# A transformer layer on one core: a planner's costs and order, the layout of the q and k parts, and where the causal mask and some evictions run

## The chip, the cores and the metric

The kernel runs on one NeuronCore of a Trainium2 chip. The metric is the time of one execution on the device in microseconds (us), the median of several runs; lower is better. The engines are TensorE (PE; its weight loads are PEld), VectorE (DVE), ScalarE (ACT), GpSimd (POOL) and SyncE (SP), which here issues nearly all DMAs. Each executes its own queue in order and waits at semaphores.

## The reference, cut to what matters

```python
B, T, C, H = 4, 2048, 256, 16          # head size 16
def attn(x):
    q, k, v = (heads(x @ W.T + b) for W, b in ((Wq, bq), (Wk, bk), (Wv, bv)))
    att = einsum('bhqd,bhkd->bhqk', q, k) / sqrt(C)      # causal
    y = einsum('bhqk,bhkd->bhqd', softmax(where(tril, att, -inf)), v)
    return merge(y) @ Wo.T + bo
def ffn(x):                             # int8 weights, x rounded by row
    scale = max(amax(abs(x), -1), 1e-6) / 127
    return int8(clip(round(x / scale))) @ weight_q.T * scale * weight_scale + bias
x = layernorm(x + attn(x))
out = layernorm(x + ffn(x))
```

## The kernel before

The 8192 tokens are cut into 16 blocks of 512, and the 64 (batch, head) pairs into 16 groups of 4 heads, four groups to a batch of four blocks. Three kinds of work run beside each other on all engines.

**Projection of block n** (16 of them): TensorE transposes x (`xT`), makes q and k in four units (`qk`) and v (`v`). `evict_qk` on VectorE adds the bias into `rest`. ScalarE and GpSimd then split each unit into three bf16 parts that sum to the f32 value: `part0` (ScalarE), `rest` (VectorE for n under 2, else GpSimd), `part1` (ScalarE), `part2` (GpSimd). SyncE stores them in HBM (`store_parts`) and later loads them for a group and a block c of 512 tokens as six stacked products of parts, 96 rows: `stacks`, twelve DMAs, a q and a k row block for each of the six terms.

**Attention of group g.** `sc` makes the scores of a query tile by 512 keys, `take` on VectorE takes their row maximum; on the diagonal a custom instruction adds the mask first (L1024), elsewhere it is a plain reduction (L1021). When a block c of the group is through, `collect` negates the maxima, GpSimd splits them in three (`split`), TensorE transposes them (`rows`), and two small DMAs (`rows_out`, `rows_in`) put them below the q stack as three more rows, so that the second product, `st` (keys by queries, 160 tiles in 40 steps of 4 heads), already has the maximum subtracted. `exp` on ScalarE (L950) fills `probs`, `mask` on GpSimd (L690) clears the upper triangle on the 16 diagonal steps, `pv` (L904) multiplies by v, `evict_out` and `store_y` take the result away after each block. While `st`, `exp` and `pv` of group g run, `sc` and `take` of group g+1 run.

**Final of block m** (after the four groups of its batch): loads of y, x and the denominators; the reciprocal goes out to HBM and comes back spread over the heads (`inv_out`, `inv_in`). On GpSimd `xb` and `mult` (L723), on TensorE the output projection `z`, on VectorE `add_z` and bn statistics, on GpSimd a chain of 14 tiny operations (`mom1`), on ScalarE the normalisation `xn`; then `amax`, `scale`, `inv`, `scaled`, `cap`, the transposes `rT`, `ffn`, `scale_ffn`, `z2`, the second statistics, `mom2`, the second normalisation `out` on ScalarE, and `store`.

The order of every engine's queue is made before the program is built, by the class `Plan`: each task has an engine, a place, a cost, a time after which its result is seen, and needs. `run` goes through a modelled time and gives each free engine the ready task of the lowest place; TensorE may not run more than 2 places ahead of its lowest task. The result only sets the order; what waits are semaphores. `plan_projection`, `plan_final` and the loops behind them give the places: a step of a group is one place, a group 40. The DMAs stand in SyncE's queue in the planned order too, and a wait holds all that is behind it. An `sp` task costs the planner 70 ns. Four PSUM banks are a ring for everything but `st` (three banks of its own) and `pv` (one).

## Time and profile before

| | |
|---|---|
| median of 3 runs | 1885.59 us (1883.4 to 1886.86) |
| the profiled execution, its span | 1889.7 us, 1887.9 us |
| busy: PE, DVE, ACT, POOL | 94%, 85%, 74%, 34% |
| mean granted TensorE clock | 0.97 |
| first exponential of group 0, of group 1 | 63.5 us, 213.6 us |
| first exponential of group 15, last exponential | 1721.2 us, 1823.5 us |

An exponential is one row of L950, and 160 of them are a group; the borders of the groups used below are the first exponential of each, counted off in that way. A busy share is that of the records; TensorE's matmuls overlap, so its share does not tell how full it is. In the timeline each line has a start, a time, the engine, line, operation and tiles, how many operations are merged, and in brackets the idle time ahead and what ended it. Waits for several semaphores are put down to the last.

### The profile page before, as it was taken

What the parts mean: (1) busy time and instruction counts of PE and PEld (TensorE: products, weight loads), DVE (VectorE), ACT (ScalarE), POOL (GpSimd) and SP (SyncE); (2) the same over time, 40 slices, a digit from 0 to 9 for tenths busy, and PEclk for the clock granted to TensorE, in tenths of its full rate; (3) what the DMA queues carried; (4) which work ended last, traced back from release to release, by engine and by line L of the source; (5) the groups of instructions that cost most, each with busy time, mean ns of one, the idle gap of its engine ahead of it and who ended that gap; (6) DMA issues with size and microseconds to landing.
All of it is one profiled execution on the core that took longest, in us unless ns stands there. A gap on an engine that the chain in (4) does not pass through costs nothing. (4 is left out here: it accounts for less than half of the span.)

```text
span 1887.9 us, 72246 instructions
## 1 busy us (share of the span) xinstructions
PE 1774.8 (94%) x29972; PEld 862.4 (46%) x29972; DVE 1601.9 (85%) x4124; ACT 1398.3 (74%) x2997; POOL 637.3 (34%) x1237
## 2 busy tenths in 40 slices
PE   7899999999899999999989999999989999999961
PEld 3334445555344444445444444445534454445421
DVE  4799888889899898889889898989989999999532
ACT  4347877777778788777777787877778777888861
POOL 5412213122335343331334262522232333311454
PEclk9989999999999999999999999999999999999975
DMA  7661413333243342415143351513233251401120
GB/s 228 184 138 63 132 57 89 98 90 101 62 111 113 86 137 70 148 59 122 40 105 101 106 153 41 131 68 98 84 87 86 62 114 39 130 15 38 44 86 29
DMA packets 168310, 176.72 MB, mean 94 GB/s; under 512 B 26992, under 2 KB 135024, under 8 KB 167984
## 3 DMA queue, kind: packets, MB, share of 16 engines
q1 hardware_dynamic: 166888, 171.42, 32.1%
q8 instruction: 237, 3.88, 0.9%
q14 instruction: 89, 0.73, 0.1%
q10 hardware_dynamic: 1096, 0.69, 0.1%
HBM read 103.61 MB, written 68.42 MB: 91 GB/s over the span
## 5 line engine op out<-in xcount | busy, mean ns | idle before, releaser
L950 ACT ACTIVATE probs<-banks 128x512 f32<-128x512 f32 (+3 forms) x2560 | 1194.6, 543 | 345.0 <-PE banks L796 338.2
L1021 DVE TENSOR_REDUCE max_part<-banks 128x1 f32<-128x512 f32 x1536 | 1001.6, 683 | 70.0 <-PE banks L796 64.2
L796 PE MATMUL banks<-q_stack,k_stack 99*32 99x512 bf16 (+3 forms) x10240 | 883.1, 350 | 12.2 <-ACT probs L950 7.0
L796 PE MATMUL banks<-k_stack,q_stack 96*32 96x512 bf16 (+3 forms) x10240 | 880.2, 352 | 9.8 <-DVE max_part L1021 3.6
L904 PE MATMUL banks<-probs,v_group 128*32 128x512 f32 (+3 forms) x5120 | 591.9, 532 | 26.8 <-POOL probs L690 26.1
L1024 DVE CUSTOM_DVE_ANT_0 masked_tile<-banks,causal 128x128 f32<-128x128 f32 (+3 forms) x1024 | 480.8, 483 | 44.3 <-PE banks L796 39.1
L796 PEld LDWEIGHTS banks<-q_stack,k_stack 99*32 99x32 bf16 x10240 | 298.7, 96 | 386.5 <-ACT probs L950 196.3
L796 PEld LDWEIGHTS banks<-k_stack,q_stack 96*32 96x32 bf16 x10240 | 301.7, 97 | 346.1 <-issue 131.9
L690 POOL TENSOR_SCALAR_AFFINE_SELECT probs<-probs 128x512 f32<-128x512 f32 x256 | 162.9, 638 | 723.3 <-ACT probs L950 692.4
L904 PEld LDWEIGHTS banks<-probs,v_group 128*32 128x32 f32 x5120 | 157.3, 110 | 107.8 <-POOL probs L690 38.8
L796 PE MATMUL banks<-xT,wT 128*32 128x512 f32 x1024 | 135.3, 618 | 0.4 <-ACT xT L962 0.4
L678 POOL TENSOR_TENSOR rest<-rest,parts 128x512 f32<-128x512 f32 x56 | 65.1, 1163 | 128.1 <-ACT parts L969 128.1
L683 POOL TENSOR_TENSOR parts<-rest,parts 128x512 bf16<-128x512 f32 x64 | 74.7, 1169 | 75.4 <-ACT parts L973 75.4
L796 PE MATMUL banks<-wT,xT 128*32 128x256 f32 x1152 | 74.6, 384 | 11.1 <-issue 11.1
L1024 DVE DVE_READ_ACCUMULATOR2_ANT max_part<- 128x1 f32 x1024 | 84.3, 82 | 0.0
L1050 DVE TENSOR_SCALAR rest<-banks,bqk 128x512 f32<-128x512 f32 x64 | 47.9, 749 | 39.2 <-PE banks L796 33.0
L985 ACT ACTIVATE z<-z,moment 128x256 f32<-128x256 f32 x112 | 64.4, 603 | 22.4 <-POOL moment L757 22.2
L969 ACT ACTIVATE parts<-rest 128x512 bf16<-128x512 f32 x64 | 40.5, 633 | 39.9 <-DVE rest L1050 39.4
L796 PE MATMUL banks<-wT,yT 128*32 128x256 f32 x896 | 58.5, 379 | 0.8 <-issue 0.5
L796 PEld LDWEIGHTS banks<-wT,xT 128*32 128x32 f32 x1152 | 40.6, 111 | 35.9 <-issue 18.8
L723 POOL TENSOR_TENSOR yT<-yT,inv 128x512 f32<-128x512 f32 x28 | 35.6, 1281 | 52.6 <-DMA yT<-y_scratch 26.3
L973 ACT ACTIVATE parts<-rest 128x512 bf16<-128x512 f32 x64 | 41.6, 650 | 14.4 <-POOL rest L678 7.6
(90 smaller groups left out, 829.8 us busy)
## 6 DMA issues: line engine op xcount, KB each, us to landing
q_stack<-q_parts SPq DMA_DIRECT2D x384, 64.0 KB, 3.0
k_stack<-k_parts SPq DMA_DIRECT2D x384, 64.0 KB, 3.1
v_scratch<-v_pad SPq DMA_DIRECT2D x32, 512.0 KB, 3.6
v_group<-v_scratch SPq DMA_DIRECT2D x64, 256.0 KB, 4.5
y_scratch<-o_sb SPq DMA_DIRECT2D x64, 256.0 KB, 4.3
q_parts<-parts SPq DMA_DIRECT2D x32, 384.0 KB, 3.0
k_parts<-parts SPq DMA_DIRECT2D x32, 384.0 KB, 3.5
x_in<-in_L_attn_x SPq DMA_DIRECT2D x18, 512.0 KB, 4.7
```

What stands on the lines that cost most here:

```text
L678: nc.gpsimd.tensor_tensor(out=rest[:, slot(u)], in0=rest[:, slot(u)], in1=parts[:, u, 0, :], op=ALU.subtract).then_inc(rest_ready, 1)
L683: nc.gpsimd.tensor_tensor(out=parts[:, u, 2, :], in0=rest[:, slot(u)], in1=parts[:, u, 1, :], op=ALU.subtract).then_inc(part2_ready, 1)
L690: nc.gpsimd.affine_select(out=tile, in_=tile, compare_op=ALU.is_ge, fill=0.0, base=0, pattern=[[0, HG], [1, P]], channel_multiplier=-1).th ...
L796: last = nc.tensor.matmul(out[lo:hi], left[:, lo:hi], right, **flags)
L904: last = nc.tensor.matmul(o_ps[h * VW:(h + 1) * VW, off:CH], v_group[g % 2][:, j, h, :], probs[:, s % PSLOTS, h, 0:w], start=(s in FIRST), ...
L950: nc.scalar.activation(probs[:, s % PSLOTS, h, 0:w], st_ps[t % PS_RING][:, 0:w], ACT.Exp, scale=SCALE).then_inc(exps_done, 1)
L969: nc.scalar.activation(parts[:, u, 0, :], rest[:, slot(u)], ACT.Copy).then_inc(part0_ready, 1)
L973: nc.scalar.activation(parts[:, u, 1, :], rest[:, slot(u)], ACT.Copy).then_inc(part1_ready, 1)
L985: nc.scalar.activation(z[s][:, t, :], z[s][:, t, :], ACT.Identity, bias=moment[:, which, 7, t:t + 1], scale=moment[:, which, 4, t:t + 1]). ...
L1021: last = nc.vector.reduce_max(slot, ps, AX_X)
L1024: last = nc.vector.tensor_tensor_reduce(out=masked_tile[:, BANK["sc", g, t], 0:keys], in0=ps[:, 0:keys], in1=causal[:, CH - keys:], scale= ...
L1050: nc.vector.tensor_scalar(rest[:, slot(u)], ring("qk", n, u), bqk[:, u:u + 1], None, ALU.add).then_inc(ring_taken[BANK["qk", n, u]], 1)
```

## The change

1. **The planner's costs.** A DMA issue on SyncE costs 430 ns, times the number of DMAs of the task. In the groups 0 to 14 (`RELAXED`) a task counts as ready only a slack (`SLACK`, 0.3 to 6 us) after its needs. A task that is not urgent is put behind the urgent ones when the last one on that engine was not urgent either (`key`).
2. **Places.** The projections of blocks 4 to 15 are spread over all 160 steps of a batch (`14 + 4.15 k` instead of `1 + 3.7 k`).
3. **Layout.** The rows of q and k within a group are ordered by dimension and then head: the columns of Wq and Wk are permuted where their transposes are copied out of PSUM, and the biases are loaded to match (8 DMAs instead of 2). The parts lie in HBM so that a stack's row is contiguous (4 KB): a stack load has six DMAs instead of twelve, q rows repeated by a stride of 0, and a store of parts has two instead of one.
4. **The mask of groups 0 and 1** is added on TensorE by one more product (identity by mask) into the same bank, so that all takes there are plain reductions.
5. **Evictions.** `evict_qk` of blocks 2 to 5 runs on ScalarE.
6. **The moments** are three tasks each instead of one, so that other tasks can be ordered between them.

```diff
+RUNS = [(0, 3), (3, 2), (5, 1)]
+STEADY = ("st", "pv", "sc")
+URGENT = STEADY + ("exp", "evict_out", "take", "collect", "copy_rows", "mask", "split")
+ISSUE_NS = 430
+SLACK = dict(mult=6000, recip=5000, xb=5000, add_z=1500, z=2500, xn=3000, amax=2000, inv=1500, scaled=2500, cap=2000,
...
+RELAXED = (0, NSTEP * (GROUPS - 1) + 10)
+    def key(self, head, engine, lax):
+        return bool(lax.get(engine)) and head[3][0] not in URGENT, head[0]
...
-                lowest = min(h[0] for h in heads)
+                lowest = min([h[0] for h in heads if h[3][0] in STEADY] or [h[0] for h in heads])
+                    if RELAXED[0] <= place < RELAXED[1]:
+                        ready += SLACK.get(task[0], 0)
-                        if best is None or place < best[0]:
+                        if best is None or self.key(head, engine, lax) < self.key(best, engine, lax):
+                lax[engine] = task[0] not in URGENT
...
-def on_sp(place, dma_ns, task, needs=()):
-    PLAN.add("sp", place, 70, dma_ns, task, needs)
+def on_sp(place, dma_ns, task, needs=(), issues=1):
+    PLAN.add("sp", place, ISSUE_NS * issues, dma_ns, task, needs)
+ACT_EVICTS = (2, 3, 4, 5)
...
-    on_pool(a["mom1"], 3600, ("mom1", m), [("bn1", m, t) for t in range(TPC)])
+    for part in range(3):
+        on_pool(a["mom1"], (1150, 2200, 1100)[part], ("mom1", m, part), [("bn1", m, t) for t in range(TPC)] + (
+            [("mom1", m, part - 1)] if part else []))
...
-    plan_projection(n, [NSTEP * G * b + 1 + (8 * j + k) * 3.7 for k in range(8)])
+    plan_projection(n, [NSTEP * G * b + 14 + (8 * j + k) * 4.15 for k in range(8)])
+ADDED_MASK = (0, 1)
...
-    qk_parts = [nc.dram_tensor(f"{n}_parts", [B * C, NC, PARTS, CH], BF16).ap() for n in "qk"]
+    qk_parts = [nc.dram_tensor(f"{n}_parts", [GROUPS, NC, PARTS, HD, HG, CH], BF16).ap() for n in "qk"]
...
+                for half in range(2):
+                    g = n // NC * G + 2 * (u % CC) + half
+                    sp.dma_start(qk_parts[u // CC][g, n % NC].rearrange("s d h t -> (d h) s t"),
+                                 parts[half * HG * HD:(half + 1) * HG * HD, u]).then_inc(parts_stored[u], 16)
...
-                for term, pair in enumerate(TERMS):
-                    for stack, scratch, part in zip((q_stack, k_stack), qk_parts, pair):
-                        rows = scratch[g * HG * HD:(g + 1) * HG * HD, c, part].rearrange("(h d) t -> d h t", d=HD)
-                        sp.dma_start(stack[term * HD:(term + 1) * HD, g % 2, c], rows
-                                     ).then_inc(stack_loaded[g % 2][c], 16)
+                for first, terms in RUNS:
+                    rows = slice(first * HD, (first + terms) * HD)
+                    q_rows = qk_parts[0][g, c, TERMS[first][0]].unsqueeze(0).broadcast_to([terms, HD, HG, CH])
+                    sp.dma_start(q_stack[rows, g % 2, c], q_rows).then_inc(stack_loaded[g % 2][c], 16)
+                    sp.dma_start(k_stack[rows, g % 2, c], qk_parts[1][g, c, 0:terms].rearrange("s d h t -> (s d) h t")
+                                 ).then_inc(stack_loaded[g % 2][c], 16)
...
+                    added = kc == c and a in ADDED_MASK
...
+                    if added:
+                        last = product(ps[:, i * P:cols], ident16[:], causal16[:], start=False, stop=True)
...
+            def evict_qk(n, u):
...
+                nc.scalar.activation(rest[:, slot(u)], ring("qk", n, u), ACT.Identity, bias=bqk[:, u:u + 1]
+                                     ).then_inc(ring_taken[BANK["qk", n, u]], 1)
...
-                if kc < c:
-                    last = nc.vector.reduce_max(slot, ps, AX_X)
+                if kc < c or g in ADDED_MASK:
+                    last = nc.vector.reduce_max(slot, ps if kc < c else ps[:, 0:keys], AX_X)
```

Three places of the order. First GpSimd late in group 3, before: the multiplication of the second final (`yT0<-yT0,inv0`; `AFFINE_SELECT` on `probs` is a mask).

```order
L707 TENSOR_TENSOR max_split<-max_rest,max_split 128x16
L723 TENSOR_TENSOR yT0<-yT0,inv0 128x512
L690 AFFINE_SELECT probs<-probs 128x4x128
L731 TENSOR_TENSOR moment<-stats 128x4
...
L715 TENSOR_TENSOR xb0<-xb0,bo_all 128x512 x2
L723 TENSOR_TENSOR yT0<-yT0,inv0 128x512
L690 AFFINE_SELECT probs<-probs 128x4x128 x3
```

And now:

```order
L744 AFFINE_SELECT probs<-probs 128x4x128
L806 TENSOR_TENSOR moment<-moment 128x4
...
L744 AFFINE_SELECT probs<-probs 128x4x128 x2
L777 TENSOR_TENSOR yT0<-yT0,inv0 128x512 x2
L769 TENSOR_TENSOR xb0<-xb0,bo_all 128x512 x2
L744 AFFINE_SELECT probs<-probs 128x4x128 x3
```

Both halves of the multiplication stand together, behind masks of the steps that they stood ahead of.

Second VectorE in front, now (it began with masked takes between projections): `max_part0` to `max_part3` are the four blocks c of a group, `v_pad` is the eviction of v, `neg_max` is `collect`.

```order
L1095 TENSOR_REDUCE max_part0<-banks 128x1 x9
L1109 TENSOR_REDUCE neg_max<-max_part0 128x16
L1117 COPY max_rows<-banks 48x128
L1136 TENSOR_TENSOR v_pad<-banks,bv_all 128x32x16 x2
L1095 TENSOR_REDUCE max_part1<-banks 128x1 x32
L1109 TENSOR_REDUCE neg_max<-max_part1 128x16
L1095 TENSOR_REDUCE max_part2<-banks 128x1 x7
```

No eviction of q or k of blocks 2 and 3 (`rest<-banks,bqk`) stands between the takes any more.

Third SyncE behind the last exponential, before (`xT<-y_scratch` and `xT<-inv_scratch` are the loads of y and 1/denominator of the last final, `inv_scratch<-den` is `inv_out`):

```order
L596 DMA den<-y_scratch 128x1x64
L608 DMA xT<-y_scratch 128x1x512 x2
L635 DMA out<-x_in 128x4x256
L619 DMA inv_scratch<-den 128x64
L629 DMA xT<-inv_scratch 128x1x512 x2
```

And now:

```order
L646 DMA den<-y_scratch 128x1x64
L658 DMA xT<-y_scratch 128x1x512 x2
L669 DMA inv_scratch<-den 128x64
L685 DMA out<-x_in 128x4x256
L679 DMA xT<-inv_scratch 128x1x512 x2
```

The denominator's store has moved ahead of the store of outputs. On GpSimd beside it, the last multiplication now stands between the two halves of `z2` of the block before, ahead of its moments.

## Rows read from the trace of the kernel before

**Rows 1.** The page, busy us, share of the span and instructions of each engine.

```profile
PE 1774.8 (94%) x29972; PEld 862.4 (46%) x29972; DVE 1601.9 (85%) x4124; ACT 1398.3 (74%) x2997; POOL 637.3 (34%) x1237
```

**Rows 2.** Timeline of PE in group 4: start, us, engine, line, operation, count.

```profile
556.24 1.03 PE L796 MATMUL banks<-xT,wT 128*32 128x512 f32 x8
557.10 0.39 PE L796 MATMUL banks<-q_stack,k_stack 99*32 99x512 bf16 x4
557.32 0.39 PE L796 MATMUL banks<-k_stack,q_stack 96*32 96x512 bf16 x4
```

**Rows 3.** Stretches between groups: length, busy PE, PEld, DVE, ACT, POOL, clock, DMA, GB/s.

```profile
0.00:63.50 63.50, 53.63 (x566) 24.86 (x570) 29.35 (x67) 22.65 (x38) 31.85 (x35) 0.97 0.76 237
63.50:213.60 150.10, 142.52 (x2149) 60.87 (x2144) 135.16 (x354) 87.36 (x186) 33.45 (x53) 0.92 0.40 105
213.60:320.30 106.70, 106.70 (x1792) 52.17 (x1784) 93.76 (x240) 83.56 (x179) 27.63 (x46) 1.00 0.31 94
...
426.10:532.80 106.70, 100.35 (x1743) 48.03 (x1739) 94.88 (x253) 81.41 (x178) 33.06 (x72) 0.97 0.32 84
532.80:648.20 115.40, 113.97 (x1968) 54.22 (x1964) 104.48 (x267) 89.69 (x192) 44.38 (x93) 1.00 0.34 101
648.20:762.40 114.20, 113.53 (x1984) 54.35 (x1979) 103.89 (x267) 93.19 (x202) 49.59 (x87) 1.00 0.38 106
762.40:869.80 107.40, 106.11 (x1820) 55.95 (x1816) 94.24 (x245) 83.41 (x180) 31.71 (x60) 1.00 0.34 104
```

**Rows 4.** Timeline of all engines late in group 3.

```profile
504.17 1.56 SPq L608 DMA_DIRECT2D yT<-y_scratch  x2
...
511.41 1.26 POOL L723 TENSOR_TENSOR yT<-yT,inv 128x512 f32<-128x512 f32 x1 [8.50 <-DMA yT<-y_scratch]
...
513.32 1.51 PE L904 MATMUL banks<-probs,v_group 128*32 128x384 f32 x8 [4.09 <-POOL probs L690]
...
516.37 1.08 ACT L950 ACTIVATE probs<-banks 128x512 f32<-128x512 f32 x2 [6.11 <-PE banks L796]
```

**Rows 5.** Timeline of DVE up to the first collected maximum of group 1.

```profile
42.12 0.29 DVE L1024 CUSTOM_DVE_ANT_0 masked_tile<-banks,causal 128x128 f32<-128x128 f32 x1 [0.25 <-PE banks L796]
...
63.24 0.68 DVE L1021 TENSOR_REDUCE max_part<-banks 128x1 f32<-128x512 f32 x1
...
132.55 0.75 DVE L1050 TENSOR_SCALAR rest<-banks,bqk 128x512 f32<-128x512 f32 x1 [1.05 <-PE banks L796]
133.22 1.88 DVE L1021 TENSOR_REDUCE max_part<-banks 128x1 f32<-128x512 f32 x3
135.01 0.68 DVE L1024 CUSTOM_DVE_ANT_0 masked_tile<-banks,causal 128x512 f32<-128x512 f32 x1
135.62 0.08 DVE L1024 DVE_READ_ACCUMULATOR2_ANT max_part<- 128x1 f32 x1
135.62 1.88 DVE L1021 TENSOR_REDUCE max_part<-banks 128x1 f32<-128x512 f32 x3
...
163.91 0.17 DVE L1035 TENSOR_REDUCE neg_max<-max_part 128x16 f32<-128x16 f32 x1
```

**Rows 6.** Timeline of POOL in group 15, then SP and POOL behind the last exponential.

```profile
1764.27 1.28 POOL L723 TENSOR_TENSOR xT<-xT 128x512 f32<-128x512 f32 x1 [10.77 <-ACT probs L950]
...
1831.90 0.50 SPq L619 DMA_DIRECT2D inv_scratch<-den  x1
...
1838.03 1.22 SPq L629 DMA_DIRECT2D xT<-inv_scratch  x2
...
1843.46 0.20 POOL L731 TENSOR_TENSOR moment<-stats 128x4 f32<-128x4 f32 x1 [0.87 <-DVE stats L1103]
...
1847.81 1.26 POOL L723 TENSOR_TENSOR xT<-xT 128x512 f32<-128x512 f32 x1
```

**Rows 7.** Chain that ended last, in group 15: start, us, what.

```profile
1756.24 2.26 DMA inv_scratch<-den
...
1759.15 4.98 DMA xT<-inv_scratch
```

**Rows 8.** The page, DMA issues: count, KB each, median us to landing.

```profile
q_stack<-q_parts SPq DMA_DIRECT2D x384, 64.0 KB, 3.0
```

More of the change, by code:

```diff
@@ L161, in run @@
                 if engine == "sp" and result:
-                    dma_free = max(dma_free, now + 1300) + result
+                    dma_free = max(dma_free, now + busy - ISSUE_NS + 1300) + result
                     seen[task] = dma_free + 700
@@ L221, in plan_projection @@
         needs = [("qk", n, u, 1)] + ([("part2", (k - 2) // (2 * CC), UNITS[(k - 2) % (2 * CC)])] if k >= 2 else [])
-        on_dve(place - 1, 560, ("evict_qk", n, u), needs, ("qk", n, u))
+        if n in ACT_EVICTS:
+            on_act(place - 1, CH, ("evict_qk", n, u), needs, ("qk", n, u), 1)
+        else:
+            on_dve(place - 1, 560, ("evict_qk", n, u), needs, ("qk", n, u))
         needs = [("evict_qk", n, u)] + ([("store_parts", n - 1, u)] if n else [])
@@ L253, in plan_final @@
     on_sp(a["load"] + 0.1, 2560, ("load_y", m), [("store_y", G * b + k, c) for k in range(G)] +
-          ([("z2", prev, 1)] if prev is not None else []))
+          ([("z2", prev, 1)] if prev is not None else []), 3)
     on_sp(a["load"] + 0.2, 2560, ("load_xb", m), [("z2", prev, 1)] if prev is not None else [])
@@ L257, in plan_final @@
     on_sp(a["inv_out"], 640, ("inv_out", m), [("recip", m)])
-    on_sp(a["inv_in"], 2560, ("inv_in", m), [("inv_out", m)] + ([("cap", prev)] if prev is not None else []))
+    on_sp(a["inv_in"], 2560, ("inv_in", m), [("inv_out", m)] + ([("cap", prev)] if prev is not None else []),
+          3)
     for w in range(2):
@@ L285, in plan_final @@
         on_pool(a["z2"] + w, 1190, ("z2", m, w), [("scale_ffn", m, w), ("xnb", m, w)])
-    on_pool(a["mom2"], 3600, ("mom2", m), [("bn2", m, t) for t in range(TPC)])
+    for part in range(3):
+        on_pool(a["mom2"], (1150, 2200, 1100)[part], ("mom2", m, part), [("bn2", m, t) for t in range(TPC)] + (
+            [("mom2", m, part - 1)] if part else []))
     on_sp(a["store"], 2560, ("store", m), [("out", m, t) for t in range(TPC)])
@@ L316 @@
         needs = [("stacks", g, c)] if t == 0 or MAXT[t - 1][0] != c else []
-        on_pe(places[t], cols * 0.4167 + 3, ("sc", g, t), needs, ("sc", g, t))
-        on_dve(places[t], cols * 1.043 + 65, ("take", g, t), [("sc", g, t)], ("sc", g, t))
+        diagonal = kc == c
+        on_pe(places[t], cols * 0.4167 + 3 + 56 * (diagonal and g in ADDED_MASK), ("sc", g, t), needs, ("sc", g, t))
+        on_dve(places[t], cols * 1.043 + (150 if diagonal and g not in ADDED_MASK else 65), ("take", g, t),
+               [("sc", g, t)], ("sc", g, t))
         if t in MAX_END:
@@ L353 @@
             needs = [("rows_in", g, c)] if s in FIRST and h == 0 else []
+            if t == 0:
+                needs += [("w", 3), ("w", 4)]
             if t >= PS_RING:
@@ L515, in ring, with by_head, by_dimension @@
             return ring_ps[BANK[entry]]
+        def by_head(row):
+            return row.rearrange("p (x h d) -> p x d h", h=HG, d=HD)
+        def by_dimension(m):
+            return wT[:, m].rearrange("p i (x d h) -> p (i x) d h", h=HG, d=HD)
         def tokens(array, n):
@@ L658, in _ @@
         def _(pool):
-            for tile, value in ((ident, 0.0), (ident16, 0.0), (causal, 0.0)):
+            for tile, value in ((ident, 0.0), (ident16, 0.0), (causal, 0.0), (causal16, 0.0)):
                 nc.gpsimd.memset(tile[:], value).then_inc(const_fill, 1)
-            pool.wait_ge(const_fill, 3)
+            pool.wait_ge(const_fill, 4)
             for tile in (ident, ident16):
@@ L724, in mult, with moments @@
                                         ).then_inc(yT_ready, 1)
-            def moments(m, which):
+            def moments(m, which, part):
                 turn, chain = 10 * m, moment_chain[which]
@@ L729, in moments @@
                 diff, both, mean, var, rstd, square, rate, shift = (moment[:, which, f] for f in range(8))
-                pool.wait_ge(stats_ready[which], TPC * (m + 1))
-                nc.gpsimd.tensor_tensor(out=diff, in0=mean_e, in1=mean_o, op=ALU.subtract)
-                nc.gpsimd.tensor_tensor(out=both, in0=m2_e, in1=m2_o, op=ALU.add)
-                nc.gpsimd.tensor_tensor(out=mean, in0=mean_e, in1=mean_o, op=ALU.add).then_inc(chain, 1)
-                pool.wait_ge(chain, turn + 1)
@@ L735, in moments @@
-                nc.gpsimd.tensor_tensor(out=square, in0=diff, in1=diff, op=ALU.mult).then_inc(chain, 1)
-                pool.wait_ge(chain, turn + 2)
-                nc.gpsimd.tensor_scalar(square, square, C / 4.0, None, ALU.mult).then_inc(chain, 1)
-                pool.wait_ge(chain, turn + 3)
-                nc.gpsimd.tensor_tensor(out=var, in0=both, in1=square, op=ALU.add).then_inc(chain, 1)
-                pool.wait_ge(chain, turn + 4)
-                nc.gpsimd.tensor_scalar(var, var, 1.0 / C, LN_EPS, ALU.mult, ALU.add).then_inc(chain, 1)
@@ L742, in moments @@
-                pool.wait_ge(chain, turn + 5)
-                nc.gpsimd.tensor_tensor(out=rate, in0=var, in1=minus_half[:], op=ALU.pow)
-                nc.gpsimd.tensor_scalar(mean, mean, -0.5, None, ALU.mult).then_inc(chain, 1)
-                pool.wait_ge(chain, turn + 6)
-                nc.gpsimd.tensor_tensor(out=square, in0=rate, in1=rate, op=ALU.mult).then_inc(chain, 1)
-                pool.wait_ge(chain, turn + 7)
-                nc.gpsimd.tensor_tensor(out=square, in0=square, in1=var, op=ALU.mult).then_inc(chain, 1)
```

96 lines of the change are left out of this document (67 added, 29 removed).

## The prediction

> **What bounds the kernel now.** The page comes first: TensorE is busy 94% of the span, VectorE 85%, ScalarE 74% [rows 1]. That the busy share of TensorE is no measure of a full TensorE shows in the timeline: a four-matmul product of 512 columns starts every 0.22 us though each lasts 0.40, and one f32 product of the projection takes 0.86 for its eight [rows 2]. By these cadences one group of four heads needs 29.0 us each for the scores that feed the maximum (`sc`), for the transposed scores (`st`) and for the product with v (`pv`), 87.0 in all; a projection block needs 11.1 (12 x 0.86 plus transposes), a final block 4.7. So I read the second view, the stretches from the first exponential of one group to that of the next, and set against each the need of the TensorE products that the order puts there:
>
> - group 3: 106.7 us taken, 91.9 needed, 14.7 lost
> - groups 4, 5, 6: 115.4, 114.2, 107.4 taken, 109.0, 109.0, 102.2 needed, 6.4, 5.2, 5.3 lost [rows 3]
>
> Groups 7 to 10 repeat 3 to 6 within 0.6 us, and 11 repeats 3. Group 3 is the one with no projection in it, and yet it takes as long as group 6 with one. VectorE is busy 94.9 of its 106.7 us, 104.5 of 115.4 in group 4. In the steady part TensorE and VectorE are both nearly full, and what is lost on top is waiting of one for the other.
>
> The extra loss of group 3 can be seen singly. SyncE issues twelve stack loads at 0.43 to 0.47 us each, and the load of yT of the next final stands behind them, issued at 504.17. GpSimd, which executes in order, sits at the multiplication by 1/denominator until 511.41 (8.50 us idle), so the causal mask behind it comes late, `pv` starts at 513.32 after 4.09 us, and ScalarE has waited 6.11 us at 516.37 [rows 4]. TensorE's granted clock for that stretch is 0.97 instead of 1.00 [rows 3]. The same stall stands in groups 7 and 11.
>
> In front, up to the first exponential of group 1 at 213.6 us, 162 us of TensorE work take 213.6 us. VectorE is the limit there: it is busy 135.2 of 150.1 us [rows 3]. The first maximum is taken at 42.12; the second set begins at 63.24, and from there 96 reductions at 0.60 us and 64 masked ones at 0.41 in the mean, 83.6 us, bring the first collected maximum of group 1 only at 163.91, 100.7 us later [rows 5]. Of the other 17 us some 4.0 are six q and k evictions (0.67 each, 132.55 to 133.22 [rows 5]), 2 are v evictions and collections, and 11 are idle.
>
> At the end there are two things. In group 15 the mask of a diagonal tile stands behind a multiplication whose transfer is not in (10.77 us idle [rows 6]). And the last final's 1/denominator is stored at 1831.90 behind a store of outputs, so that its load back is issued at 1838.03, 6.1 us later [rows 6], where a block before needed 2.26 [rows 7]; the last multiplication then starts at 1847.81 behind a chain of moments [rows 6].
>
> **The change, part by part.** The sum is made against the profiled execution, 1889.7 us with its span of 1887.9; it lies 4.1 us above the median of 1885.59, so what comes off is taken off the median.
>
> *Front: -13.* Evictions of q and k of blocks 2 to 5 go to ScalarE. Six of them lay in the stretch above, 4.0 us off VectorE; ScalarE, busy 87.4 of 150.1 us [rows 3], takes them. The stack load has 6 issues instead of 12, the maxima of c = 0 stand together instead of between pieces of a projection, and the order now counts an issue at 0.43 us. I take the first maximum at 40 and the second set at 62.5 (0.7 gained): the projection of block 2 now comes after the first set, so little is won before it. Of the 11 idle us I take 8 as gone, since the waits at 79 to 98 us come from projections that stand between the maxima, and those now come after the second set. 0.7 + 4.0 + 8 is 13. Bounds: 3, if only evictions less a wait go; 22, if all the idle time and the earlier start come through.
>
> *Mask added on TensorE in groups 0 and 1: 0.* 128 products of 128 columns, 0.053 us each, are 6.8 us of TensorE. On VectorE nothing comes back: after a masked tile the next operation starts 0.61 us later (135.01 to 135.62), after a plain reduction 0.60, and the read of the accumulator lies under the next operation [rows 5]. In group 0 the cost lies under VectorE's limit; in group 1 it stands in the need below.
>
> *Groups 1 and 2: -4.6.* The order puts the projections over the whole of each batch's four groups, so the need falls from 103.0 to 101.4 and from 102.2 to 99.2. VectorE, from which the evictions of blocks 4 and 5 are gone, covers that.
>
> *Groups 3 to 11: -17.* The needs of a batch (3 to 6) become 101.1, 105.4, 105.2, 100.5, in sum 412.2 as before. The group without a projection is gone, and so is the stall: on GpSimd the multiplication of the second final now comes after the three masks that it held up. I take 5.6 us lost in each, the mean of groups 4 to 6: 434.6 for a batch instead of 443.7, 9.1 less, twice, and 106.7 instead of 105.9 for group 11. VectorE's 397.5 us a batch (94.9, 104.5, 103.9, 94.2 [rows 3]) leave room: 99.4 of 108.7 a group. Bounds: 3.7 lost in each, as in groups 1 and 2 (106.7 for a need of 103.0 [rows 3]), gives another 17; the 7.9 that groups 3 to 6 lose now (31.6 / 4) gives 21 back. The moments in three pieces let a mask pass; they are part of this term, since their 4.3 us (1843.46 to 1847.81 [rows 6]) are one of the things a mask waits for.
>
> *Groups 12 to 14: 0.* The need goes from 275.9 to 277.4; VectorE remains full.
>
> *Group 15: -5.* Both masks that stood behind a multiplication with a transfer outstanding now stand ahead of it. I take 5, half of the 10.8 that GpSimd idled at the first of them.
>
> *Behind the last exponential: -5.* The denominator's store goes ahead of the output store: back at about 1834 instead of 1838. The multiplication moves ahead of half of the sum before it and of the moments: 1841.7 instead of 1847.81, 6.1 less, and a piece of the other moments (1.1) gets between. What is late next is the same chain of products, moments and normalisation as before; the normalisations stay as they were.
>
> Sum: 13 + 4.6 + 17 + 0 + 5 + 5 = 45: 1844.7 for such an execution, 1841 by the median.
>
> **The rivals.**
>
> *The planner's slack does more.* All eleven middle groups lose 3.7: 17 more, 1824. For it: masks and multiplications are now ordered with 6 us in hand, and ScalarE no longer gets four or more operations in a row that are not exponentials. Against: groups 4 to 6 are as full on VectorE afterwards.
>
> *Only the ends come.* If the waiting of TensorE and VectorE for each other is what the whole batch costs, however projections are spread, 443.7 stays: 13 + 10 of the 45 remain, and 1863 comes out. For it: VectorE at 88 to 91% of each stretch [rows 3].
>
> *It gets slower: the q loads become long.* The new q load reads one block of 16 rows three (or two) times over, as a repeated outer dimension, 192 and 128 KB (before, every stack load was one of 64 KB [rows 8]). If a transfer is shared out by that outer dimension, three and two of the 16 DMA engines carry 64 KB each. The first stretch moves 237 GB/s at a share of 0.76 [rows 3], 19.5 GB/s an engine, so each takes 3.4 us and both 6.7, where a whole stack load of 768 KB, over all 16, takes 2.5. The nearest row is the load of 1/denominator, with eight outer repeats and 512 KB: 4.98 us [rows 7], the 3.4 of 64 KB an engine and some 1.6 of latency. What is queued behind it on SyncE (rows of maxima, yT, 1/denominator) is 4.2 us later; if such a transfer holds a mask once for each of the 60 loads of groups 1 to 15, 250 us; it decides from eleven (45 / 4.2). With one in each of 14 groups: 59 us, 1841 + 59 = 1900. Against: four loads a group stand some 10 us apart, and the rows of maxima are ready half a group early. The Trainium skill (DMA: Bandwidth & Descriptors, Rules for kernel authors) says just this: a leading zero-stride broadcast of c copies confines a DMA to at most c engines. The 4.98 us agree with eight engines. In the front I have counted the longer landing: 40, not 38.
>
> *It does nothing.* Gains of the front used up by waits in the middle: 1885.
>
> **How the numbers follow.** Forecast 0.53, more slack 0.14, only the ends 0.17, slower 0.10, nothing 0.06. About 0.2% (4 us) is what a measurement here can tell from no change. Faster 0.84, within 0.2% 0.06, slower 0.10. The range reaches down past the rival with more slack to where the front also gives its upper bound and the end a little more (1824 - 9 - 7 = 1808), and up past the case of only the ends, most of the way to that case with the front's lower bound (1863 + 10 = 1873, cut to 1870): 1808 to 1870. Above it lie the slower rival, the one of no change and little else. All these cases but those two have the same sign.
>
> **What would show it.** The first exponential of group 1 at about 200 us instead of 213.6, and the first collected maximum of group 1 at 151. Groups 3 to 6 alike, 105 to 111 us, with no wait of 8 us on GpSimd for yT. The clock at 1.00 in all of groups 1 to 11. ScalarE's last exponential some 40 us earlier, and 59 to 60 us behind it to the end instead of 64. I am wrong if the q loads land over 6 us after issue and GpSimd or TensorE is shown waiting for them, or if the batch still takes 443 us.

## The result: 11 us less instead of 45

The changed kernel takes 1874.17 us in the median (1871.77 to 1877.92, 5 runs), the kernel before 1885.59: a ratio of 0.9941, 95% interval 0.9923 to 0.9959. The profiled execution took 1873.15, its span is 1871.3. The sign is as forecast, the size is a quarter, and the time lies above the range.

The view of the stretches between groups, of the changed kernel (length; busy time of PE, PEld, DVE, ACT, POOL; granted clock; DMA share; GB/s), against [rows 3]:

```profile
0.00:65.34 65.34, 50.06 (x586) 24.74 (x590) 26.06 (x44) 25.15 (x42) 31.49 (x36) 0.95 0.77 216
65.34:212.16 146.82, 142.00 (x2510) 67.77 (x2503) 129.14 (x250) 90.11 (x191) 33.13 (x52) 0.94 0.38 104
212.16:316.94 104.78, 104.64 (x1856) 57.68 (x1848) 90.24 (x220) 82.98 (x179) 22.67 (x41) 1.00 0.32 92
...
419.88:525.81 105.93, 105.29 (x1845) 48.98 (x1841) 96.17 (x248) 83.88 (x181) 33.63 (x61) 1.00 0.35 94
525.81:641.72 115.91, 113.73 (x1928) 51.52 (x1922) 104.33 (x272) 87.70 (x192) 48.19 (x95) 1.00 0.37 101
641.72:753.90 112.18, 110.57 (x1916) 54.97 (x1908) 102.06 (x263) 90.38 (x197) 45.84 (x94) 1.00 0.36 104
753.90:859.67 105.77, 105.19 (x1821) 58.57 (x1821) 95.51 (x250) 84.56 (x181) 31.47 (x59) 1.00 0.36 98
...
1404.90:1511.13 106.23, 103.54 (x1817) 47.48 (x1813) 98.07 (x261) 82.14 (x181) 39.01 (x87) 1.00 0.33 90
1511.13:1615.74 104.61, 99.75 (x1732) 44.86 (x1728) 96.13 (x254) 82.91 (x182) 34.40 (x83) 1.00 0.26 73
1615.74:1713.83 98.09, 96.22 (x1699) 42.89 (x1694) 93.48 (x251) 79.28 (x175) 27.01 (x55) 1.00 0.19 56
1713.83:1811.65 97.82, 90.85 (x1548) 42.44 (x1540) 60.95 (x135) 85.16 (x187) 47.15 (x97) 1.00 0.20 64
1811.65:1871.30 59.65, 12.89 (x200) 7.63 (x200) 14.84 (x31) 16.94 (x32) 30.26 (x73) 0.55 0.15 50
```

The borders are again the first exponentials of the groups. With the same borders of before, each term of the sum has its measured size:

| stretch | before | after | forecast | found |
|---|---|---|---|---|
| up to group 1 | 213.6 | 212.2 | -13 | -1.4 |
| groups 1, 2 | 212.5 | 207.7 | -4.6 | -4.8 |
| groups 3 to 11 | 994.9 | 985.0 | -17 | -9.9 |
| groups 12 to 14 | 300.2 | 308.9 | 0 | +8.8 |
| group 15 | 102.3 | 97.8 | -5 | -4.5 |
| behind the last exponential | 64.4 | 59.7 | -5 | -4.8 |

The sum found is -16.6, the difference of the two spans; some 5 of it are where the two profiled executions lie about their medians (4.1 us above before, 1.0 below now); by the medians the gain is 11.4. Three terms hold within half a microsecond, three miss, all to the same side.

**Front.** VectorE's timeline of the changed kernel, against [rows 5], and what VectorE waited for from 63 to 214 us (total, times, longest):

```profile
41.52 2.67 DVE L1095 TENSOR_REDUCE max_part<-banks 128x1 f32<-128x128 f32 x7 [3.46 <-PE banks L853]
...
58.95 0.69 DVE L1136 TENSOR_TENSOR v_pad<-banks,bv_all 128x512 f32<-128x512 f32 x1 [1.03 <-PE banks L853]
65.97 16.02 DVE L1095 TENSOR_REDUCE max_part<-banks 128x1 f32<-128x512 f32 x32 [6.33 <-PE banks L853]
...
158.74 0.17 DVE L1109 TENSOR_REDUCE neg_max<-max_part 128x16 f32<-128x16 f32 x1
...
DVE max_part L1095 <- PE banks L853: 22.2, 29, 6.3
```

The first maximum comes at 41.5 (forecast 40), the second set begins at 66.0 (62.5) and ends at 158.7 (151); from there to the first exponential of group 1 it takes 53.4 us, where before it took 49.7. VectorE has lost its six evictions; its takes now wait 22.2 us for scores in the whole stretch from 63 to 214 us, before 9.1. The largest of these waits, 6.3, lies ahead of the second set. From the first reduction of that set to the collected maximum (length, busy times, clock, DMA as above), before and now:

```profile
63.24:163.91 100.67, 93.09 (x1302) 35.91 (x1302) 91.16 (x240) 49.28 (x106) 26.20 (x38) 0.88 0.46 117
```

```profile
65.97:158.74 92.77, 87.95 (x1516) 37.44 (x1508) 86.09 (x168) 47.69 (x101) 19.31 (x32) 0.91 0.44 123
```

So in the set VectorE has 5.1 us less to do, and idles 6.7 us instead of 9.5.

**SyncE.** The timeline of SP at the head of group 4, and the page's landing time of the v loads (KB, median us):

```profile
536.86 0.42 SPq L638 DMA_DIRECT2D y_scratch<-o_sb  x1
537.33 9.87 SPq L633 DMA_DIRECT2D v_group<-v_scratch  x4
547.24 2.52 SPq L570 DMA_DIRECT2D max_scratch<-max_rows  x1
...
v_group<-v_scratch SPq DMA_DIRECT2D x64, 256.0 KB, 8.7
```

The four issues behind the stack loads take 9.87 us (2.26 in group 4 of before), and the loads land 8.7 us after issue (4.5 before). The page gives no landing for stack loads; from the records of the semaphores that DMAs raise, their last piece lands 8.7 us after the last issue in the median of 64 loads, 3.2 before.

**Middle and end.** GpSimd late in group 3 and in group 4, then SP and POOL behind the last exponential (against [rows 4, 6]):

```profile
516.89 0.63 POOL L744 TENSOR_SCALAR_AFFINE_SELECT probs<-probs 128x512 f32<-128x512 f32 x1 [8.84 <-ACT probs L1013]
...
541.27 2.51 POOL L777 TENSOR_TENSOR yT<-yT,inv 128x512 f32<-128x512 f32 x2 [1.74 <-DMA yT<-y_scratch]
...
1819.22 0.33 SPq L669 DMA_DIRECT2D inv_scratch<-den  x1
...
1822.53 1.22 SPq L679 DMA_DIRECT2D xT<-inv_scratch  x2
...
1829.12 2.48 POOL L777 TENSOR_TENSOR xT<-xT 128x512 f32<-128x512 f32 x2
```

The multiplication waits 1.74 us where it waited 8.50, and the mask beside it waits for its exponential alone. The load of 1/denominator is issued 10.9 us behind the last exponential (1822.53 - 1811.65) instead of 14.6, the last multiplications start 6.9 us earlier against that mark (17.5 instead of 24.3).

### The profile page after: what moved, and what is told of

The parts are those of the page before. It is cut to its first block and busy times, and to the rows that moved or that the text cites. A ratio compares the mean times of both kernels' runs of the same rounds, so it can differ in the third digit from the quotient of the medians.

```text
span 1871.3 us, 72704 instructions
## 1 busy us (share of the span) xinstructions
PE 1777.4 (95%) x30484; PEld 860.4 (46%) x30484; DVE 1593.3 (85%) x3980; ACT 1403.7 (75%) x3013; POOL 639.6 (34%) x1239
## 5 line engine op out<-in xcount | busy, mean ns | idle before, releaser
L1095 DVE TENSOR_REDUCE max_part<-banks 128x1 f32<-128x512 f32 (+3 forms) x1664 | 1048.6, 667 | 95.7 <-PE banks L853 90.1
L853 PE MATMUL banks<-k_stack,q_stack 96*32 96x512 bf16 (+3 forms) x10240 | 864.3, 351 | 11.2 <-DVE max_part L1095 5.1
L853 PE MATMUL banks<-q_stack,k_stack 99*32 99x512 bf16 (+3 forms) x10240 | 849.6, 349 | 18.4 <-ACT probs L1013 13.1
L1098 DVE CUSTOM_DVE_ANT_0 masked_tile<-banks,causal 128x128 f32<-128x128 f32 (+3 forms) x896 | 422.2, 481 | 56.2 <-PE banks L853 52.4
L1098 DVE DVE_READ_ACCUMULATOR2_ANT max_part<- 128x1 f32 x896 | 72.7, 81 | 0.0
L853 PEld LDWEIGHTS banks<-xT,wT 128*32 128x32 f32 x1024 | 32.5, 112 | 42.8 <-issue 31.3
L1047 ACT ACTIVATE parts<-rest 128x512 bf16<-128x512 f32 x64 | 40.9, 639 | 13.4 <-DVE rest L1129 9.9
L1177 DVE BATCH_NORM_STATS2 stats<-z 128x6 f32<-128x256 f32 x112 | 45.9, 417 | 5.1 <-POOL z L834 4.9
L825 POOL TENSOR_TENSOR xb<-z,fbias_all 128x512 f32<-128x512 f32 x28 | 35.3, 1280 | 36.3 <-ACT z L1059 36.1
```

Source lines behind the costliest of these rows:

```text
L825: nc.gpsimd.tensor_tensor(out=xb[s][:, half], in0=z[s][:, half], in1=over_tiles(fbias_all, 2), op=ALU.add).then_inc(xnb_ready, 1)
L853: last = nc.tensor.matmul(out[lo:hi], left[:, lo:hi], right, **flags)
L1047: nc.scalar.activation(parts[:, u, 1, :], rest[:, slot(u)], ACT.Copy).then_inc(part1_ready, 1)
L1095: last = nc.vector.reduce_max(slot, ps if kc < c else ps[:, 0:keys], AX_X)
L1098: last = nc.vector.tensor_tensor_reduce(out=masked_tile[:, BANK["sc", g, t], 0:keys], in0=ps[:, 0:keys], in1=causal[:, CH - keys:], scale= ...
L1177: nc.vector.bn_stats(stats[:, which, t, :], z[s][:, t, :]).then_inc(stats_ready[which], 1)
```

## The experiments

They are numbered, and the next section names them as [run 1] and so on. Unless said otherwise each is the changed kernel with the edit shown. A ratio is that to the kernel before, with its 95% interval; the changed kernel has 0.9941.

**1. The q loads.** The waits of the issues and the late landings point to them.

```diff
-q_rows = qk_parts[0][g, c, TERMS[first][0]].unsqueeze(0).broadcast_to([terms, HD, HG, CH])
-sp.dma_start(q_stack[rows, g % 2, c], q_rows).then_inc(stack_loaded[g % 2][c], 16)
+for term in range(first, first + terms):
+    sp.dma_start(q_stack[term * HD:(term + 1) * HD, g % 2, c], qk_parts[0][g, c, TERMS[first][0]]
+                 ).then_inc(stack_loaded[g % 2][c], 16)
```

> The changed kernel with each q row block of a stack loaded by a DMA of its own (six q DMAs of 64 KB instead of three with repeats of 3, 2 and 1; the k loads and the planner's costs, and so the order, as they are). Theory A (the repeated q loads run on three and two DMA engines and so land late): a stack load lands about 4 us after its last issue instead of 8.7 (median), the first maximum of the kernel comes at 37 to 39 us instead of 41.5, SyncE's four v_group issues no longer take 9.87 us in group 4, and the kernel takes 3 to 7 us less than the changed one, a ratio to the kernel before of about 0.991. Theory B (the late landing is hidden but for the first load): the first maximum comes earlier and the time stays within 2 us, ratio 0.994.

0.9884 (0.9855 to 0.9913), span 1866.1. VectorE's timeline in front, SP's at the head of group 4, and the v loads of the page:

```profile
38.78 2.68 DVE L1096 TENSOR_REDUCE max_part<-banks 128x1 f32<-128x128 f32 x7 [0.55 <-PE banks L854]
...
60.84 2.42 DVE L1096 TENSOR_REDUCE max_part<-banks 128x1 f32<-128x512 f32 x5 [4.92 <-PE banks L854]
...
533.30 2.89 SPq L634 DMA_DIRECT2D v_group<-v_scratch  x4
...
v_group<-v_scratch SPq DMA_DIRECT2D x64, 256.0 KB, 4.7
```

Theory A holds: the first set begins 2.7 us earlier, the second 5.1, the first exponential of group 1 comes at 208.7 instead of 212.2. Three more issues for each load, and yet it lands 3.2 us after the last of them instead of 8.7. The other gain is in group 13, 102.2 us instead of 104.6. There, in the changed kernel, VectorE waits 1.98 us at `add_z` for a store of outputs that is late:

```profile
1519.51 0.69 DVE L1150 TENSOR_TENSOR z<-banks,xb 128x512 f32<-128x512 f32 x1 [1.98 <-DMA out<-z]
```

That wait is gone. Groups 1 to 12 keep their lengths within 0.2 us: there the late landings were hidden, as the prediction's counter-argument had it.

**2. What the planner holds TensorE back by.** The changed order puts two `st` in a row 53 times in groups 4 and 8 (13 times in group 4 before), and TensorE loses 10.5 us to its need there.

```diff
-lowest = min([h[0] for h in heads if h[3][0] in STEADY] or [h[0] for h in heads])
+lowest = min(h[0] for h in heads)
```

> The changed kernel with one line of the planner as before: the lowest place that holds TensorE back is again that of any of its tasks, not of st, pv and sc alone. Theory A (TensorE loses time where the order puts two st products in a row, since the second waits for ScalarE's exponential): the order has some 25 such pairs in groups 4 and 8 instead of 53 and 38 to 42 in groups 12 to 14 instead of 49 to 54; groups 4 and 8 lose about 6 us each to TensorE's need instead of 10.5, groups 12 to 14 together some 6 less than their 31.5; about 1860 us, ratio 0.987. Theory B (those groups lose time because VectorE is full there, the pairs only follow from it): losses stay at 10.5, ratio 0.994.

1.0275 (1.0251 to 1.0299), a span of 1936.6, 65 us longer than the changed kernel's, which neither theory had. Groups 3, 4 and 5 lose 12.3, 13.7 and 20.5 us to their need, though group 4 has half the pairs. In group 5 TensorE waits, in its own queue, for a step of a final (`r` is what `cap` writes):

```profile
PE banks L851 <- DVE r L1195: 8.2, 2, 4.3
```

The line is a part of the change that the prediction did not price. The likely reason, which these 8.2 us show only in part: steps that the slack makes late are the lowest place, and hold back the scores.

**3. The mask on TensorE, off.** `ADDED_MASK = ()`.

> The changed kernel with no mask added on TensorE (groups 0 and 1 are masked on VectorE as all others). Theory A (from about 100 us on TensorE is the limit of the front, so its 6.8 us of mask products are paid): VectorE's second set of maxima stays as long, but the way from the first collected maximum of group 1 to its first exponential takes 49 to 50 us instead of 53.4; first exponential of group 1 at 207 to 209 us instead of 212.2, ratio 0.991 to 0.992. Theory B (VectorE is the limit and masked takes are dearer): first exponential at 212 or later, ratio 0.994 or above.

0.9911 (0.9886 to 0.9936). From the first collected maximum to the first exponential of group 1 it takes 50.2 us as theory A says, but the maximum itself comes at 160.7, 1.9 later, and the exponential at 210.8. Kernels that leave the order in front as it is (7, 14 and 15 below) put it at 211.2 to 213.3, so the 1.3 us lies within their spread. The mask costs TensorE 3 us behind the maxima and gives VectorE 2 ahead of them.

**4. The spread alone, in the kernel before.**

```diff
-    plan_projection(n, [NSTEP * G * b + 1 + (8 * j + k) * 3.7 for k in range(8)])
+    plan_projection(n, [NSTEP * G * b + 14 + (8 * j + k) * 4.15 for k in range(8)])
```

> The kernel before with the places of the projections alone changed (14 + 4.15 k). Theory A (the spread makes the gain of groups 3 to 11): groups 3, 7 and 11 lose 5 to 6 us each instead of 14 to 15, the needs of the other groups fall by 2 to 4 us, a batch takes 435 to 440 us instead of 444, ratio 0.994 to 0.990. Theory B (the stall on GpSimd comes from the order of masks and multiplications, which the planner's costs make): the stall of about 8 us stays in one group of a batch, ratio 0.998 to 1.002.

1.0034 (1.0018 to 1.0049). Groups 3 to 6 take 448.5 us instead of 443.7. The group without a projection is gone, the stall isn't. The stretch of group 3, then GpSimd's timeline and TensorE's waits in groups 3 to 6:

```profile
418.01:532.34 114.33, 108.97 (x1871) 51.86 (x1867) 99.49 (x259) 85.84 (x186) 42.27 (x80) 0.97 0.37 101
...
511.48 1.26 POOL L723 TENSOR_TENSOR yT<-yT,inv 128x512 f32<-128x512 f32 x1 [9.18 <-DMA yT<-y_scratch]
...
PE banks L904 <- POOL probs L690: 7.7, 4, 4.8
```

In front the spread alone brings 3.2 us (first exponential of group 1 at 210.4), more than the whole change does there: four pieces of the projections of blocks 4 and 5 leave that stretch, 4.7 us of TensorE's need. It also takes the four evictions of block 4 from among the takes ahead of the first collected maximum (before they stood there at 132.55, 139.98, 149.86 and 160.21 us; in this run the first comes at 163.34, behind that maximum at 160.55).

**5. The slack off.** `RELAXED = (0, 0)`.

> The changed kernel with the planner's slack off (RELAXED empty), its other rules and costs as they are. The spread of projections alone took 448.5 us for groups 3 to 6 (the changed kernel 439.8, the kernel before 443.7). Theory A (the slack is what orders masks ahead of multiplications whose transfer is late): without it a stall of 4 to 8 us on GpSimd is back in groups 3 to 6, the batch takes 446 to 455 us, ratio 1.00 to 1.01. Theory B (the order of urgent before not urgent, or the other costs, do it): the batch stays within 3 us of 439.8, and groups 12 to 14 fall back from 309 us towards the 300 of before, ratio 0.990 to 0.994.

0.9989 (0.9975 to 1.0003). Groups 3 to 6 take 449.8 us, groups 7 to 10 444.8; GpSimd's waits in group 3:

```profile
POOL yT L777 <- DMA yT<-y_scratch: 7.2, 1, 7.2
POOL yT L777 <- DMA inv<-inv_scratch: 6.3, 1, 6.3
```

Theory A: the slack makes the gain of the middle, 10.0 and 5.5 us a batch, and nearly the whole gain of the kernel hangs on it. Groups 12 to 14 are 303.6 us long without it.

**6. Evictions back on VectorE.** `ACT_EVICTS = ()`.

> The changed kernel with evict_qk of blocks 2 to 5 back on VectorE. Theory A (my term: each eviction taken off VectorE's queue in front is 0.67 us of the end): first collected maximum of group 1 some 5 us later than 158.7, first exponential of group 1 at 216 to 217. Theory B (VectorE waits for TensorE in front, so an eviction fits in its idle time): first exponential at 211 to 213 as now, ratio 0.994; then the evictions on ScalarE brought nothing.

0.9946 (0.9927 to 0.9965). The first exponential of group 1 comes at 214.3, the first collected maximum at 160.8, both 2.1 later: between the theories. The view of the second set, and VectorE's waits from 63 to 214 us:

```profile
65.80:160.82 95.02, 88.39 (x1506) 37.75 (x1502) 88.27 (x172) 45.10 (x97) 18.97 (x32) 0.91 0.42 118
...
DVE max_part L1095 <- PE banks L853: 11.0, 23, 1.3
DVE rest L1124 <- PE banks L853: 7.6, 3, 4.8
```

Of the evictions that come back only three stand within the second set (at 83.67, 85.61 and 92.35 us), since the spread keeps those of block 4 behind it, as in run 4. VectorE is 2.2 us busier in the set, idles as long as in the changed kernel (6.8 and 6.7 us), and the set is 2.3 us longer. What stands in the set comes through, then, as theory A has it; it is three evictions and not six. That the waits of takes fall from 22.2 us to 11.0 is in large part another label: the wait ahead of the set, 6.3 us, now stands at an eviction (4.8 of the 7.6). Against the 211.2 to 213.3 of the kernels named in run 3, the evictions are worth 1.0 to 3.1 us of the first exponential.

**7, 8. Slack for groups 0 to 11 only; the urgent rule off.** `RELAXED = (0, NSTEP * (GROUPS - 4))`; `lax[engine] = False`.

> The changed kernel with the slack for groups 0 to 11 only. Theory A (the slack is too long where no projection and fewer finals compete, so that steps of the finals are pushed late and together): groups 12 to 14 take 300 to 303 us instead of 308.9, ratio 0.989 to 0.991. Theory B (the rule of urgent before not urgent, or the places, does that): 307 to 311, ratio 0.994.

> The changed kernel without the rule that a task that is not urgent goes behind the urgent ones after another such. Theory A (the rule spreads the final's work between exponentials and takes, and makes the gain of groups 3 to 11): a batch takes 444 to 450 us instead of 439.8, ratio 0.998 to 1.003. Theory B (the rule splits the chain of a final and makes it late): groups 4, 8 and 12 to 14 get 2 to 4 us shorter each, ratio 0.985 to 0.990. If neither, 0.994.

0.9948 (0.9930 to 0.9967) and 0.9927 (0.9909 to 0.9945). The first makes group 12 longer (114.7 us) and 13 and 14 shorter (197.1 instead of 202.7): the border costs more than it gives. The second changes a batch from 439.8 to 442.2 and groups 12 to 14 from 308.9 to 305.3: neither theory, a little of both.

**9, 10. Less work on VectorE, more on TensorE.** `ACT_EVICTS = tuple(range(2, 16))`; `ADDED_MASK = tuple(range(16))`.

> The changed kernel with evict_qk of blocks 6 to 15 on ScalarE too. Theory A (VectorE is the limit of groups 3 to 11: their lengths are its busy time plus 10 to 12 us each): about 14 evictions of 0.67 to 0.74 us less on VectorE in groups 3 to 6, so that the batch takes 428 to 433 us instead of 439.8, the same for groups 7 to 10; ratio 0.980 to 0.986. Theory B (TensorE's need and the waiting for ScalarE's exponentials set the length): the batch stays at 438 to 444, since ScalarE gets the work, ratio 0.993 to 0.998.

> The changed kernel with the causal mask added on TensorE in all groups: 64 products of 128 columns more in each of groups 2 to 15, 3.4 us of TensorE, with plain reductions on VectorE that free it for the same time as the masked ones. Theory A (VectorE is the limit): groups 3 to 14 keep their lengths within 1 us each, only group 2, which TensorE limits, gets 2 to 4 us longer; ratio 0.995 to 0.999. Theory B (TensorE is the limit, the rest is waiting on top of its need): 3 us more in each of groups 2 to 14, 40 us, ratio 1.012 to 1.018. Theory C (the reads of the accumulator, 0.08 us each, do cost VectorE time): 3 to 5 us less in each of groups 3 to 11, ratio 0.975 to 0.985.

0.9927 (0.9903 to 0.9951) and 1.0017 (1.0003 to 1.0030). The sums of groups 3 to 6, of the first and of the second:

```profile
sum 440.24, PE 434.87 PEld 208.97 DVE 389.87 ACT 354.02 POOL 159.92; mean PE 108.72 PEld 52.24 DVE 97.47 ACT 88.50 POOL 39.98
```

```profile
sum 446.58, PE 444.70 PEld 228.51 DVE 394.41 ACT 348.26 POOL 160.04; mean PE 111.17 PEld 57.13 DVE 98.60 ACT 87.07 POOL 40.01
```

Eight us less of VectorE (398.1 to 389.9) leave the batch where it was, 440.2 against 439.8: VectorE, for all its 90 to 91%, does not limit a batch alone. ScalarE has the work instead (354.0 us against 346.5), and the run does not tell whether it took over as a limit; in group 4 it takes only 0.6 us off VectorE (103.7 instead of 104.3). In the second run TensorE's need, 13.6 us more, costs 6.8, with 3.7 us less for VectorE and an order of its own: TensorE is the limit in part, and the waiting on top of its need shrinks as the need grows (group 4: 114.1 us with 107.5 needed, against 115.9 with 105.4).

**11, 12. Against pairs of `st`; and with single q loads.** The second is the edit of 1 and this rule.

```diff
-        return bool(lax.get(engine)) and head[3][0] not in URGENT, head[0]
+        return bool(lax.get(engine)) and head[3][0] not in URGENT, engine == "pe" and head[3][0] == "st" and lax.get("last") == "st", head[0]
```

> The changed kernel with one more rule in the planner: TensorE takes no second st in a row while another product is ready. The order then has 26 pairs of st in groups 4 and 8 instead of 53, and 38, 30, 22 in groups 12 to 14 instead of 52, 54, 49. Theory A (the short waits of TensorE at st, 6.2 us in group 4 and 18.6 in groups 12 to 14, come from pairs of st that outrun ScalarE's exponential): they fall by half, groups 4 and 8 take 112 to 113 us instead of 115.9, groups 12 to 14 together 302 to 305 instead of 308.9; ratio 0.984 to 0.990. Theory B (the pairs only show that sc is held up by VectorE; TensorE then waits at sc instead): lengths as in the changed kernel within 1 us, ratio 0.993 to 0.996.

> The kernel of the rule against pairs of st, and with each q row block loaded by a DMA of its own. If both gains stand by themselves: the 5 to 6 us of the q loads (3.5 in front, 2.4 in group 13) beside whatever the rule gives: ratio 0.979 to 0.986 by theory A, 0.988 to 0.990 by theory B. If the late loads were part of the waits in group 13 that the rule meets, the sum is 2 us smaller.

0.9996 (0.9986 to 1.0005) and 0.9980 (0.9969 to 0.9992). Group 4 has half the pairs and still loses 10.2 us; the rest of the kernel gets worse. The theory of the pairs falls. The q loads bring 2.6 us of span beside it (1886.0 to 1883.4), in front.

**13 to 16. What was left.** 13 is 1 and 3 together; 14 sets the planner's cost of a masked take back from 150 to 65; 15 switches the urgent rule off from group 12 on (`and head[0] < NSTEP * (GROUPS - 4)` in `key`); 16 is 1, 3 and 15 together.

> The changed kernel with each q row block loaded by a DMA of its own and no mask added on TensorE. Alone, the first brought the first exponential of group 1 from 212.2 to 208.7, the second to 210.8. Theory A (two separate costs of the front): both together 206.5 to 208, span about 1863 to 1865, ratio 0.986 to 0.988. Theory B (one hides the other): 208.5 or later, ratio 0.989 to 0.990.

> The changed kernel with the planner's cost of a masked take as before (65 ns on top of its columns instead of 150; a cost, not an operation). Theory A (the longer cost makes the order hold back sc in diagonal steps and so the losses of groups 4 and 8): groups 4 and 8 lose 6 to 8 us instead of 10.5, a batch takes 434 to 437 instead of 439.8, ratio 0.988 to 0.991. Theory B (it doesn't matter): 438 to 441, ratio 0.994. Theory C (the true cost is nearer 150, and without it masks and takes collide again): 443 or more, ratio 0.997 or above.

> The changed kernel with the rule that puts tasks that are not urgent behind urgent ones for groups 0 to 11 only. Theory A (the rule costs groups 12 to 15 their 4 us, as its removal everywhere suggests: 402.7 us for groups 12 to 15 instead of 406.7): groups 12 to 15 take 402 to 404, batches as now, ratio 0.991 to 0.993. Theory B (the gain there came from what groups 8 to 11 handed on): 405 to 408, ratio 0.994.

> Three things taken out of the changed kernel at once: the repeats in the q loads, the mask on TensorE, the urgent rule in groups 12 to 15. If they add: first exponential of group 1 at 207, groups 12 to 15 at 401 to 404, some 1859 to 1862 of span, ratio 0.983 to 0.986. If the rule brings nothing: ratio 0.987.

0.9893 (0.9875 to 0.9911), 0.9914 (0.9895 to 0.9933), 0.9913 (0.9896 to 0.9931), 0.9884 (0.9864 to 0.9904). In 13 the first exponential of group 1 is at 208.4, as with the q loads alone (208.7): nearer to theory B. The mask's two effects cancel: without it the second set takes 96.6 us instead of 94.3, and the way behind it 50.1 instead of 53.5. In 14 groups 4 and 8 lose 8.6 and 8.8 us instead of 10.5, group 5 0.6 more, and the batch takes 438.5: mostly theory B. In 15 groups 12 to 15 take 404.2 us instead of 406.7: 2.5 of the 4.3 that they are longer than before. 16 is the shortest span, 1863.9, first exponential of group 1 at 207.9 and groups 12 to 15 at 403.1. It and 1 are the best here, by a per cent and a bit better than the kernel before; between the two the runs don't decide.

## Why the prediction missed, by its own steps

**Front, forecast -13, found -1.4.** I had a second set that begins at 62.5 and takes 88.5 us, and an unchanged way of 49.7 behind it; found are 66.0, 92.8 and 53.4. Three steps failed. The start was to come 0.7 us earlier and came 2.7 later; single q loads take 5.1 of that back [run 1]. Of the idle time in the set 8 us were to go, and 2.8 went (9.5 to 6.7), while VectorE's busy time there fell by 5.1, more than the 4.0 of the six evictions: the term that failed is the idle time, not the evictions. And the way behind it, which I kept, got 3.7 longer.

Most of that last piece is the mask on TensorE. It was put at 0 because "on VectorE nothing comes back" and because TensorE's share lay under VectorE's limit. Neither held. In the runs without it, whose order in front differs a little, the way takes 50.1 to 50.2 us [runs 3, 13, 16], in the changed kernel and its variants with it 53.4 to 53.9; and VectorE is busy 88.3 us in the set of run 3, 86.1 with the mask on TensorE. The two cancel to within the spread [runs 3, 13]: the zero was right by luck.

"VectorE is the limit there" is true only as long as TensorE is ahead. With the q loads mended 208.7 remains, 8.7 us above my 200: the set begins 1.7 earlier than forecast, but it and the way behind it are 5.8 and 3.8 too long, with TensorE busy in every slice of 10 us from 120 us on. Its clock may have a part in that: granted are 0.54 and 0.77 from 110 to 120 and to 130 us in run 1, 0.70 and 0.62 in the changed kernel, 0.78 and 0.50 before. What this costs in front no run here separates.

**The q loads.** I named the mechanism, and gave it a price of 59 us as a rival and of 2 us in the first maximum. It is real: loads that land 5.5 us later, VectorE late by 2.7 and 5.1 us in front, a store late in group 13; it costs 5.2 us of span [run 1], not 59, since from group 1 to 12 everything that waits for a stack has the time. Here the trace agrees with what the Trainium skill (DMA: Bandwidth & Descriptors, Rules for kernel authors) says, that a leading zero-stride broadcast of c copies keeps a DMA to at most c engines: of 96 raises of a load's semaphore, 16 for each of six DMAs, the records hold 71. If the four plain ones have their 64, seven are left for the two repeated loads together, in place of 32.

**Groups 3 to 11, forecast -17, found -9.9.** The sentence "the group without a projection is gone, and so is the stall" joined two things. The spread by itself makes the batch 4.8 us longer and leaves the stall in [run 4]; the slack takes it out [run 5], and only with the changed rule for `lowest` [run 2]. The reading of the order was right (masks first, then both multiplications, 1.74 us of wait). What failed is the term of 5.6 us lost in each group, a mean of groups 4 to 6 before: found are 4.9, 10.5, 7.0 and 5.3, in all 27.7 instead of 22.4 a batch. Groups 3, 7 and 11 are as forecast or better. In groups 4 and 8 some 6 of the 10.5 us are waits of a few ten ns ahead of an `st`, and their cause stays open: neither pairs of `st` [run 11] nor the urgent rule [run 8, 10.2 us]; the cost of a masked take in the planner moves 2 us of it and gives part to the next group [run 14]. VectorE's load was hardly changed there in run 9. A rival that no run tests is ScalarE, whose exponentials free the banks that `st` writes: run 9 gave it 2.6 us more in group 4, and the group took 117.5 us instead of 115.9.

**The rival "only the ends come"** (1863) had for it VectorE's 88 to 91% of a batch, and that share is no proof of a limit [run 9]. Its condition, that the waiting of TensorE and VectorE for each other is the cost however projections are spread, was not refuted: the spread alone shortened no batch [run 4], and a batch came out nearer to its 443.7 than to my 434.6.

**Groups 12 to 14, forecast 0, found +8.8.** The term counted TensorE's need (1.5 more) and took the waiting as unchanged. VectorE has 3.4 us more to do there (287.7 instead of 284.3) and idles 5.4 longer. Of it the q loads make 2.4 [run 1]; without the urgent rule anywhere they are 3.6 shorter, without slack anywhere 5.3 [runs 8, 5], but taken out from group 12 on alone these give 2.5 and -2.9 [runs 15, 7]: what groups 8 to 11 hand on matters too. That was not pulled apart further.

**Groups 1 and 2, group 15, the end:** -4.8, -4.5, -4.8 against -4.6, -5, -5. Groups 1 and 2 rested on a need where TensorE is the limit. The end rested on the place of two instructions in the order: the load back moved by 3.7 us where 4 were counted, the last multiplication by 6.9 where 5 were. In group 15 the multiplications that held up masks moved as read, but the 5 was half of a wait, with no row for the half; that it fits so closely is luck. With the same order and single q loads the group takes 99.1 us, 3.2 less than before [run 1].

## What to carry to other kernels

A busy engine next to a waiting one is not yet the limit: take work off it, as in run 9, before pricing anything by it, and look where the work went; if a term counts freed time on one engine, look up how far the engine that feeds it is ahead. A stall that is seen as one row, with one cause ahead of it in a queue, could be priced well here (4.8 us for 5 at the end); a term of 0 may hide two that cancel; a mean loss per group can't be carried over to another order. A load that saves issues by repeating its source can land later than the many it replaces: compare the landing, not the count.

## What the runs showed that was not expected

Nine DMAs for a stack (6 of 64 KB and 3 for k) land 3.2 us after the last issue, as twelve did; six with repeats 8.7. SyncE pays as well: four issues behind them took 9.87 us, 2.89 with single loads. And a batch with 13.6 us more TensorE work and 3.7 us less for VectorE is only 6.8 longer [run 10]: half of the added work went into time that TensorE had waited.
